# An attention tower's TensorE schedule: two tile modes only, and steps taken four at a time

### Which function is being tuned?

```python
q, k, v, t = map(to_heads, jnp.split(_layernorm(h) @ W_qkv, 4, axis=-1))
attn1 = jax.nn.softmax(jnp.einsum('bhid,bhjd->bhij', q, k) * scale, axis=-1)
out1 = jnp.einsum('bhij,bhjd->bhid', attn1, v)
attn2 = jnp.exp(-jnp.abs(pos[None, :] - pos[:, None]) / math.e)
out2 = jnp.einsum('ij,bhjd->bhid', attn2 / attn2.sum(-1), t)
out = jnp.concatenate([out1, out2], axis=-1).transpose(0, 2, 1, 3).reshape(b, n, 2 * h * dh)
h = h + out @ W_out + b_out
```

### What was edited?

Steps go in groups of four: 16 score passes with the four maxima between them, then the value matmuls of the same four steps, with one projection ahead of them and one behind. The score passes are entries of the timetable one by one. Every projection is now a pair of 128 by 64 matmuls in plain float32 (q and k had three passes on high and low parts); only the transposes of the tokens keep the whole array. The negated maxima reach their row by DMA where they were transposed on TensorE and copied by ScalarE, and a maximum loads every fourth query column. The two decay scans become one result, so that one matmul serves where two did. The ring of probabilities grows from 5 to 6. The output of the values has two buffers. The diff, cut:

```diff
-            first = g // 2 * 2
-            pe.append((first + 0.35 * (g % 2), ("qk", u, s)))
-            act.append((first + 0.36 + 0.39 * (g % 2), ("exp", u, s)))
-            pe.append((first + 2 + 1.3 + 0.1 * (g % 2), ("pv", u, s)))
+            first, n = g // GROUP * GROUP, g % GROUP
+            for i in range(PASSES):
+                pe.append((first + 0.13 * (PASSES * n + i), ("qk", u, s, i)))
+            act.append((first + 0.13 * PASSES * (n + 1) - 0.05, ("exp", u, s)))
+            pe.append((first + 2.5 + 0.3 * n, ("pv", u, s)))
...
             elif kt == 1:
-                dve.append((g + 0.35, ("sum", u, half)))
+                dve.append((first + 2.5, ("sum", u, half)))
         for n in range(2 * TPB):
-            x = s0 - 10 + n // 2 * 2 + (0.7 if n % 2 else -0.05)
+            x = s0 - TPB + n // GROUP * GROUP + (-0.01, 0.64, 1.29, 2.09)[n % GROUP]
             pe.append((x, ("max", u, n // 2, n % 2)))
-            dve.append((x + 0.15, ("red", u, n // 2, n % 2)))
-        for x, kind, half in ((-16, "k", 0), (-14, "k", 1), (-12, "q", 0), (-8, "q", 1)):
...
-            pe.append((s0 + x + 0.9, ("v", u, half)))
-        for x, half in ((-2, 0), (6, 1)):
-            pe.append((s0 + x + 0.9 - early, ("row", u, half)))
-            act.append((s0 + x + 1.2 - early, ("row", u, half)))
+        for x, kind, half in ((-13.7, "k", 0), (-12.3, "k", 1), (-9.7, "q", 0), (-5.7, "q", 1)):
+            pe.append((s0 + x, (kind, u, half)))
...
+        for x, half in ((-8.3, 0), (-4.3, 1)):
+            pe.append((s0 + x, ("v", u, half)))
+        for x, half in ((0, 0), (8, 1)):
+            dve.append((s0 + x - 1.5, ("neg", u, half)))
+            sp.append((s0 + x - 1.4, ("row", u, half)))
...
                         if n >= 1:
-                            dve.wait_ge(misc_full, MISC_FULL["row", (n - 1) // 2, (n - 1) % 2])
-                        nc.vector.tensor_reduce(nm[:, :, 0::DHEAD], mx2[:, tiles, :, :], AX.X, ALU.max, negate=True).then_inc(neg_set, 1)
+                            dve.wait_ge(row_in, 32 * n)
+                        nc.vector.tensor_reduce(nm[:].rearrange("p a t -> p t a"), mx2[:, tiles, :, :], AX.X, ALU.max, negate=True).then_inc(neg_set, 1)
...
+                    elif kind == "both":
+                        if part:
+                            dve.wait_ge(scanned, SCANNED["fwd", u, 1])
+                            nc.vector.tensor_scalar(start[:], fwd[:, SEQ - 1:SEQ], DECAY / (1 - DECAY ** 2), None, ALU.mult).then_inc(start_set, 1)
+                            dve.wait_ge(start_set, u + 1)
+                            if u > 0:
+                                dve.wait_ge(misc_full, MISC_FULL["tp", u - 1, 1])
+                        else:
+                            dve.wait_ge(scanned, SCANNED["both", u, 1])
+                        nc.vector.tensor_tensor_scan(both[:, cols(part)][:, ::-1], rate[:], fwd[:, cols(part)][:, ::-1],
+                                                     start[:] if part else both[:, HALF:HALF + 1], ALU.mult, ALU.add).then_inc(scanned, 1)
...
-                        if kt == 0:
-                            pe.wait_ge(copied, COPIED["row", u, half])
+                        if kt == 0 and i == PASSES - 1:
+                            pe.wait_ge(row_in, 32 * (2 * u + half + 1))
...
-                        dst = [s_ps[g % 2][:, cols(a)] for a in two]
...
-                        last.then_inc(s_full, 1)
+                            dst = s_ps[g % 2][:, cols(a)]
+                            if i == 0:
+                                nc.tensor.matmul(dst, kh[p][r, keys], qh[p][r, cols(half)], start=True, stop=False)
+                            elif i == 1:
+                                nc.tensor.matmul(dst, kh[p][r, keys], ql[p][r, cols(half)], start=False, stop=False)
+                            elif i == 2:
+                                nc.tensor.matmul(dst, kl[p][r, keys], qh[p][r, cols(half)], start=False, stop=False)
+                            else:
+                                last = nc.tensor.matmul(dst, onr[r, :], mr[half][r, :], start=False, stop=True)
+                        if i == PASSES - 1:
+                            last.then_inc(s_full, 1)
...
                         for a, r in enumerate(heads):
-                            last = nc.tensor.matmul(max_tile(n)[:, a, :], qh[p][r, t * P:(t + 1) * P], kh[p][r, cols(kt)], start=True, stop=True)
+                            queries = qh[p][r, cols(t // QUAD)][:, t % QUAD::QUAD]
+                            last = nc.tensor.matmul(max_tile(n)[:, a, :], queries, kh[p][r, cols(kt)], start=True, stop=True)
...
-                        w = whl[:, 2 * (u % PAIRS) + (kind == "k")]
-                        nc.tensor.matmul(place(e), w[:, 0, :], xh[:, cols(part)], start=True, stop=False)
-                        nc.tensor.matmul(place(e), w[:, 1, :], xh[:, cols(part)], start=False, stop=False)
-                        nc.tensor.matmul(place(e), w[:, 0, :], xl[:, cols(part)], start=False, stop=True).then_inc(misc_full, 1)
+                        w = wqk_s[:, 2 * (u % PAIRS) + (kind == "k"), :]
+                        for a, r in enumerate(heads):
+                            last = nc.tensor.matmul(place(e)[r, :], w[:, r], xf[:, cols(part)], start=True, stop=True)
...
+                            for r in heads:
+                                last = nc.tensor.matmul(bank[r, t * P:(t + 1) * P], xf[:, kt * P:(kt + 1) * P][:, r], wv_s[:, off:off + 2 * DHEAD],
+                                                        start=True, stop=True)
...
-                    elif kind == "row":
-                        wait_bank(e)
-                        pe.wait_ge(neg_set, 2 * u + part + 1)
-                        for t in range(TPB // 2):
-                            last = nc.tensor.transpose(bank[:, t * P:(t + 1) * P], nm[:, t, :], c.ident[:])
...
-                            nc.tensor.matmul(bank[:, t * P:(t + 1) * P], fwd[:, token::TPB], m2[:], start=True, stop=False)
-                            last = nc.tensor.matmul(bank[:, t * P:(t + 1) * P], bwd[:, token::TPB], m2[:], start=False, stop=True)
+                            for r in heads:
+                                last = nc.tensor.matmul(bank[r, t * P:(t + 1) * P], both[:, token::TPB][:, r], m2[:], start=True, stop=True)
...
-                                last = nc.tensor.matmul(place(e)[:, t * DIM:(t + 1) * DIM], ov[:, (PAIRS * u + k) % (2 * PAIRS), tile * P:(tile + 1) * P],
-                                                        wo1[:, k, :], start=(k == 0), stop=(k == PAIRS - 1))
+                                tokens = ov[:, (PAIRS * u + k) % (2 * PAIRS), tile * P:(tile + 1) * P]
+                                for r in heads:
+                                    last = nc.tensor.matmul(place(e)[r, t * DIM:(t + 1) * DIM], tokens[:, r], wo1[:, k, :],
+                                                            start=(k == 0), stop=(k == PAIRS - 1))
...
+                    if kind == "row":
+                        sp.wait_ge(neg_set, n + 1)
+                        if n == 0:
+                            sp.wait_ge(init, 4)
+                        if u > 0:
+                            sp.wait_ge(s_full, STEPS * (u - 1) + TPB * (part + 1))
+                        for a, r in enumerate(heads):
+                            sp.dma_start(mr[part][r.start:r.start + 1, :].bitcast(F32), nm[:, a, :].bitcast(F32)).then_inc(row_in, 16)
...
```

More of the change, by code:

```diff
@@ L54 @@
 STEPS = 2 * TPB
-RING = 5
+RING = 6
 CHUNK = HALF // P
+PASSES = 4
+GROUP = 4
 STAGE = STEPS * PAIRS
@@ L61, in timetable @@
 def timetable():
-    pe, act, dve, pool = [], [], [], []
+    pe, act, dve, pool, sp = [], [], [], [], []
     for u in range(NPAIR):
@@ L89, in timetable @@
-        for x, half in ((-6, 0), (-4, 1)):
-            pe.append((s0 + x + 0.9, ("v", u, half)))
-            act.append((s0 + x + 1.2, ("v", u, half)))
-        for x, half in ((-2, 0), (6, 1)):
-            early = 1.1 if u + half == 0 else 0
-            dve.append((s0 + x - 1 + 0.05, ("neg", u, half)))
-            pe.append((s0 + x + 0.9 - early, ("row", u, half)))
-            act.append((s0 + x + 1.2 - early, ("row", u, half)))
-        for x, half in ((8, 0), (16, 1)):
[L98 to L101, removed]
+            dve.append((x + 0.1, ("red", u, n // 2, n % 2)))
@@ new lines, in timetable @@
+        for x, kind, half in ((-13.7, "k", 0), (-12.3, "k", 1), (-9.7, "q", 0), (-5.7, "q", 1)):
+            pe.append((s0 + x, (kind, u, half)))
+            act.append((s0 + x + 0.15, (kind, u, half)))
+            dve.append((s0 + x + 0.3, (kind, u, half)))
+        for x, half in ((-8.3, 0), (-4.3, 1)):
+            pe.append((s0 + x, ("v", u, half)))
+            act.append((s0 + x + 0.15, ("v", u, half)))
+        for x, half in ((0, 0), (8, 1)):
+            dve.append((s0 + x - 1.5, ("neg", u, half)))
+            sp.append((s0 + x - 1.4, ("row", u, half)))
@@ L102, in timetable @@
```

(158 more changed lines are left out.)

31 lines of the change are left out of this document (7 added, 24 removed).

### What does the profiler show before the change?

How to read it: one execution, slowest core, us unless ns; L and a number is a source line. 1 busy time by engine, 2 the same in 40 slices (tenths; PEclk the granted TensorE clock), 3 DMA queues, 4 the chain that set the end, 5 groups by cost and what they waited for, 6 DMA issues and landing times. The chain is left out here.

```text
span 1007.0 us, 15560 instructions
## 1 busy us (share of the span) xinstructions
PE 899.1 (89%) x5528; PEld 552.0 (55%) x5528; DVE 569.4 (57%) x858; ACT 467.9 (46%) x740; POOL 669.4 (66%) x397
## 2 busy tenths in 40 slices
PE   0689998999999989999999899999999994526996
PEld 0445554566556545565565446655655554426996
DVE  3666677554655675457557754565566313643664
ACT  1345565544444655445446554454445432414664
POOL 3548887776966877768657577676577760572675
PEclk9899999999999999999999899999999996557999
DMA  4200111000011110000000000000000004342331
GB/s 159 67 1 12 30 40 32 12 12 12 11 28 28 27 32 12 11 11 12 13 12 11 11 11 12 12 12 11 13 12 22 12 12 152 128 142 75 91 90 37
DMA packets 39413, 36.23 MB, mean 36 GB/s; under 512 B 22827, under 2 KB 30375, under 8 KB 39344
## 3 DMA queue, kind: packets, MB, share of 16 engines
q1 hardware_dynamic: 34512, 22.69, 8.4%
q0 software_dynamic: 4832, 12.63, 4.0%
HBM read 27.00 MB, written 8.10 MB: 35 GB/s over the span
## 5 line engine op out<-in xcount | busy, mean ns | idle before, releaser
L443 POOL TENSOR_TENSOR psum_keys<-psum_keys,probs 128x1024 f32<-128x1024 f32 x192 | 467.5, 2435 | 223.3 <-ACT probs L469 208.0
L535 DVE TENSOR_REDUCE mx<-max_scores 128x2 f32<-128x1024 f32 x252 | 308.2, 1223 | 246.1 <-PE max_scores L661 245.5
L469 ACT ACTIVATE probs<-scores 128x1024 f32<-128x1024 f32 x256 | 250.4, 1025 | 245.0 <-PE scores L645 245.0
L674 PE MATMUL values<-probs,v 128*64 128x512 f32 x1024 | 250.2, 610 | 0.0
L661 PE MATMUL max_scores<-k_hi,q_hi 64*128 64x512 f32 x504 | 116.1, 457 | 18.1 <-DVE mx L535 17.3
L674 PEld LDWEIGHTS values<-probs,v 128*64 128x64 f32 x1024 | 62.5, 137 | 107.7 <-issue 83.3
L661 PEld LDWEIGHTS max_scores<-k_hi,q_hi 64*128 64x128 f32 x504 | 47.8, 186 | 118.6 <-issue 85.6
L639 PE MATMUL scores<-q_hi,k_hi 64*128 64x512 f32 x512 | 102.0, 394 | 0.0
L645 PE MATMUL scores<-max_rows,ones_rows 64*128 64x512 f32 x512 | 101.9, 393 | 0.0
L643 PE MATMUL scores<-q_hi,k_lo 64*128 64x512 f32 x512 | 101.8, 393 | 0.0
L641 PE MATMUL scores<-q_lo,k_hi 64*128 64x512 f32 x512 | 101.6, 392 | 0.0
(11 more groups left out here) (162 smaller groups left out, 1108.1 us busy)
## 6 DMA issues: line engine op xcount, KB each, us to landing
den<-den_inverse_rows SPq DMA_DIRECT2D x64, 128.0 KB, 3.0
xs<-sorted_rows SPq DMA_DIRECT2D x39, 129.0 KB, 2.1
expert_weights<-experts SPq DMA_DIRECT2D x8, 578.0 KB, 7.8
sorted_rows<-pad_row_s SPq DMA_DIRECT2D x9, 129.0 KB, 3.1
den_by_query<-den SPq DMA_DIRECT2D x64, 2.0 KB, 2.0
den_inverse_rows<-den_by_query SPq DMA_DIRECT2D x64, 2.0 KB, 1.5
out<-row_out,row_id POOLq DMA_INDIRECT x39, 2.6
probs<-wqk SPq DMA_DIRECT2D x1, 512.0 KB, 3.7
```

The costliest lines, as they stand in the source:

```text
L443: nc.gpsimd.tensor_tensor(ps[half][:], ps[half][:], pr[:, g % RING, :], ALU.add).then_inc(key_sums, 1)
L469: nc.scalar.activation(pr[:, g % RING, :], s_ps[g % 2][:], ACT.Exp, scale=SCALE).then_inc(exp_done, 1)
L535: nc.vector.tensor_reduce(mx2[:, t, :, kt], max_tile(STEPS * u + 2 * t + kt), AX.X, ALU.max).then_inc(red_done, 1)
L674: last = nc.tensor.matmul(o_ps[r, :], vb[p][:, kt, r], pr[:, g % RING, cols(a)], start=(kt == 0), stop=(kt == TPB - 1))
```

### How long did it take before?

| | before |
|---|---|
| time, median of 3 runs | 1010.06 us (1008.48 to 1011.36) |
| profiled execution: own time, span | 1008.71 us, 1007.0 us |
| busy: TensorE, VectorE, ScalarE, GpSimd | 899.1, 569.4, 467.9, 669.4 us |
| steps (exponentials) in all, between 150 and 806 us | 256, 214 |
| reductions of maxima on VectorE | 252, 308.2 us, 1223 ns each |
| sums of probabilities on GpSimd | 192, 467.5 us, 2435 ns each |

### What did the forecast say?

The prediction took TensorE to bound the kernel: less work there would give 930 to 945 us unhindered, waits for reductions would give back 32 to 55 us, leaving 25 to 50 us gained, so 972 us, range 938 to 1004 us.

### Faster or slower?

New time over old: 1.0655, so slower.

| | before | after |
|---|---|---|
| time, median | 1010.71 us (4 runs) | 1076.67 us (4 runs, 1076.37 to 1077.67) |
| ratio, 95% interval | | 1.0655 [1.0631, 1.0679] |
| profiled span | 1007.0 us | 1074.5 us |
| TensorE goes on behind the last value matmul of the attention | at 825.2 us | at 887.8 us |

The loss lies in the attention: the stretch from there to the end grew only from 181.8 to 186.7 us. In the same window as the earlier trace rows TensorE is now busy for 597.50 us of 656 instead of 643.25, and it gets through 199 exponentials instead of 214: 656 us over these counts is 3.30 us a step instead of 3.07. The granted clock of the window is 0.98 against 0.99 before, so the clock can explain about 7 of the 66 us at most (an estimate, 1% of 656 us).

A forecast was written before the change was run, and what follows sets the result against it.

The forecast's parts named there:

- the size of the wait for the reductions: Score phase: one PSUM tile makes TensorE wait about 0.5 us a group; with the k term, 32 to 55 us given back.
- the low part of k ahead of a reduction: On VectorE, where this work goes ahead of the reduction, TensorE waits another 1 us per head pair.
- The strided query columns: Loads for 256 maxima: 0.25 us more each, on top of the reduction's wait, ending near 1030 us; slower at all 0.11.
- The gain from less TensorE work: TensorE in attention: unhindered, a head pair takes about 44 to 45 us instead of 49.0, the kernel 930 to 945 us.
- the decay matmuls: Two groups of 4.0 us per batch of four head pairs, expected to halve: another 1.0 us saved per head pair.
- a switch, put at 0.1 us: Tile switches on TensorE: some 24 a head pair become about 9, saving another 1.5 us per head pair.
- The sum itself: Whole kernel: gain from less TensorE work, less the waits given back, was written as 25 to 50 us remaining.

### Why the prediction of 972 us was wrong

The main cause: the four-step timetable put only five or six score passes, 1.2 to 1.4 us, between maxima that all go through one PSUM tile, and a maximum cannot start before VectorE has reduced the one ahead (the kernel waits for it: `pe.wait_ge(red_done, n)`). With the old timetable of groups of two, where eight passes lie between two maxima, and all operations of the change kept, the kernel took 979.26 us; with groups of four it took 1076.67 us. The four-step timetable costs 97 us. Cutting each reduction to a quarter of its columns, groups of four kept, brought 997.78 us: 79 us of the loss hang on the reduction's time. That the old timetable also moves other work, and that a short reduction also frees VectorE for other work, leaves the exact share of the loop open.

- The step that failed is the size of the wait for the reductions. The prediction had this mechanism and gave it 32 to 55 us; 79 us came back with the short reduction. It put 1.7 us from maximum to maximum (0.43 us until the reduction starts and 1.23 us for the reduction), read where a maximum stood in a stream of matmuls. After a wait it is 1.94 us, because the load of the weights waits for the reduction too and then stands in the open: the reduction starts 0.67 us after the maximum, 0.12 of it because of the strided query columns, which the sum had left out (1.82 us from maximum to maximum with neighbouring columns). Three distances that would need 1.40, 1.40 and 1.63 us at six and seven passes of 0.233 us take 5.83 us, 1.4 us of waiting a group where about 0.5 was put; 64 groups make about 90 us by this reading, 75 us by the shorter score phase of the run with the short reduction. The other part of the term, the low part of k ahead of a reduction, was put at 1 us per head pair and is 0.7 us (2.62 us from maximum to maximum, against 1.94).
- The strided query columns were named as the strongest way to a slower kernel, with 0.25 us for every maximum. With neighbouring columns the kernel took 1052.44 us, so the stride costs 24 us, not 64. A strided maximum in a stream takes 0.23 us until the next pass, like any pass, and 0.46 us after a wait or a switch, where a plain one takes 0.34. So the stride made waits and switches longer and was not the main cause. The Trainium skill, "SBUF — State Buffer", in Specifications (TRN2) says that SBUF has 16-byte lines and that each cross to a new line costs; a step of four float32 meets a new line with every column, and the trace agrees: a load for the maxima takes 306 ns on average with the stride and 185 ns in the kernel before, without it.
- What the prediction did not see: the denominator's matmuls and a projection now follow one another on the one misc bank of PSUM, and twice a head pair TensorE waits about 0.75 us for ScalarE's copy. With the denominator's matmuls moved among the values the kernel took 1051.58 us: 25 us. It did not see either that the row of maxima comes late: 15.1 us in 5 waits, which the groups of two do not have. The two longest, 5.3 and 6.7 us, come where the transfer of the row was issued right behind two transfers of token rows on the same queue. Behind the longest, from 380 to 384 us, the granted clock was 0.50, the lower level of 1.2 GHz, and a pass took about 0.43 us, so such a wait costs more than its own time. This was read from the trace and not tried alone.
- The gain from less TensorE work was put at 65 to 80 us. All of the change but the four-step timetable gained 31 us. That run is not the whole test, since it keeps the value groups of two steps, but it shows one price that the gain left out: each of the 128 maxima behind a switch takes 0.46 us with the stride, not 0.34, about 15 us. Its waits for reductions are 5.5 us more than before (22.8 against 17.3). The run with the short reduction, less the 25 and 14.4 us of the two other waits that it still has, gives about 958 us as an estimate for groups of four without waits, where 930 to 945 was put; what else is missing was not separated. Two terms of the gain came in: the decay matmuls, expected to halve from 4.0 us a group, take 1.07 us, less than half, and a switch, put at 0.1 us, costs 0.1 to 0.15 (a maximum ahead of a switch takes 0.32 us where a pass takes 0.23, and the values of four steps, with two switches fewer, fell from 3.74 to 3.44 us). The Trainium skill, "TensorEngine Tiling (Array Packing)", in Key Properties says that changing the tiling mode drains the engine; this trace agrees in that each change has a price.
- The sum itself was loose: 65 to 80 us gained less 32 to 55 us given back leaves 10 to 48 us, where the prediction wrote 25 to 50.

The parts together: 31 us gained by the rest of the change and 97 us lost by the four-step timetable are the 66 us measured. The 79, 25 and 15 us of waits add up to 119; a gain by fewer switches (0.18 us a group in the values, from 1.81 us for two steps to 3.44 for four, about 12 us) takes some back, and the waits overlap, so that sum is a rough one.

### What carries over to other kernels?

Before work is grouped to save switches, take the loop through the one shared buffer from start to start (producer, signal, consumer, signal) and compare it with the time that the new order leaves between two uses; a group that bunches the producers can lose more than its switches were worth, as here: 97 us against about 12. Measure that loop as it is after a wait, with the weight load in it, not in a stream where the load is hidden. When jobs are moved, look for two that now meet on one bank. A second tile for the maxima, or groups of four with the denominator moved and the maxima further apart at once, were not tried.

### What was not expected of the hardware?

- A weight load that follows a semaphore wait is not hidden here: the load of a maximum waits for the reduction as its matmul does, and a strided maximum takes 0.46 us until the next pass there and 0.23 us in a stream, a plain one 0.34 us.
- A single strided maximum set among value matmuls of another tile mode costs 0.70 us (4.14 instead of 3.44 us), three times its own pass: two switches and a load in the open come with it.
